# Second cross attention of a decoder kernel: two or four places for raw weight items

## The diff under test

`e_raw` becomes four places of 640 float32 per partition, at four separate addresses, each with a semaphore of its own (two of them taken over from the feed-forward stage, with a base count). Item q of every group goes to place q. Items 2 and 3 of group 0 are loaded once the last row copies of the causal attention have landed, as places 2 and 3 lie on its tiles; each later load waits for the low half of the item four earlier, where it waited for the one two earlier. The small load `f_tab` of the next stage, which shares an address with place 2, waits for the last low half.

```diff
-        e_raw = at("e_raw", 66, [2, ITEM], F32)
+        e_raw = [at(f"e_raw{i}", (66, 68.5, 180, 203)[i], [ITEM], F32) for i in range(4)]
-        e_in = [sem(f"e_in{i}") for i in range(2)]
+        e_in = [Again(sem("e_in0"), 0), Again(sem("e_in1"), 0), Again(c_up, STEPS), Again(c_gate, STEPS)]
         def sync_e(sp):
-            with sp.Fori(1, 24) as i:
-                for j in range(2):
-                    sp.wait_ge(e_wlo, 2 * i + j - 1)
-                    sp.dma_start(e_raw[:, j, :], io["we"][2 * i + j, :, :]).then_inc(e_in[j], 16)
+            for i in range(2):
+                sp.wait_ge(d_stack[i], stacked(B - 1, 2 + i))
+            for j in range(2, 4):
+                sp.dma_start(e_raw[j][:, :], io["we"][j]).then_inc(e_in[j].sem, 16)
+            with sp.Fori(1, 12) as i:
+                for j in range(4):
+                    sp.wait_ge(e_wlo, 4 * i + j - 3)
+                    sp.dma_start(e_raw[j][:, :], io["we"][4 * i + j, :, :]).then_inc(e_in[j].sem, 16)
         def scalar_item(act, group, q):
-            act.wait_ge(e_in[q % 2], 16 * (2 * group + q // 2 + 1))
+            act.wait_ge(e_in[q].sem, e_in[q].past(16 * (group + 1)))
             act.nop(nofuse=True)
-            nc.scalar.mul(ew[:, group % 2, 0, q, :], e_raw[:, q % 2, :], WS).then_inc(e_whi, 1)
+            nc.scalar.mul(ew[:, group % 2, 0, q, :], e_raw[q][:, :], WS).then_inc(e_whi, 1)
         def sync_f(sp):
+            sp.wait_ge(e_wlo, 4 * 12)
             sp.dma_start(f_tab[:, :], io["f_tab"]).then_inc(f_tab_in.sem, 16)
```

More of the change, by code:

```diff
@@ L1744, in sync_e_first @@
             for j in range(2):
-                sp.dma_start(e_raw[:, j, :], io["we"][j]).then_inc(e_in[j], 16)
+                sp.dma_start(e_raw[j][:, :], io["we"][j]).then_inc(e_in[j].sem, 16)
         def sync_e(sp):
-            with sp.Fori(1, 24) as i:
-                for j in range(2):
-                    sp.wait_ge(e_wlo, 2 * i + j - 1)
-                    sp.dma_start(e_raw[:, j, :], io["we"][2 * i + j, :, :]).then_inc(e_in[j], 16)
+            for i in range(2):
+                sp.wait_ge(d_stack[i], stacked(B - 1, 2 + i))
+            for j in range(2, 4):
+                sp.dma_start(e_raw[j][:, :], io["we"][j]).then_inc(e_in[j].sem, 16)
+            with sp.Fori(1, 12) as i:
+                for j in range(4):
+                    sp.wait_ge(e_wlo, 4 * i + j - 3)
+                    sp.dma_start(e_raw[j][:, :], io["we"][4 * i + j, :, :]).then_inc(e_in[j].sem, 16)
         def scalar_item(act, group, q):
-            act.wait_ge(e_in[q % 2], 16 * (2 * group + q // 2 + 1))
+            act.wait_ge(e_in[q].sem, e_in[q].past(16 * (group + 1)))
             act.nop(nofuse=True)
-            nc.scalar.mul(ew[:, group % 2, 0, q, :], e_raw[:, q % 2, :], WS).then_inc(e_whi, 1)
+            nc.scalar.mul(ew[:, group % 2, 0, q, :], e_raw[q][:, :], WS).then_inc(e_whi, 1)
         def vector_item(vec, group, q):
             vec.wait_ge(e_whi, 4 * group + q + 1)
-            nc.vector.scalar_tensor_tensor(out=ew[:, group % 2, 1, q, :], in0=e_raw[:, q % 2, :], scalar=WS,
+            nc.vector.scalar_tensor_tensor(out=ew[:, group % 2, 1, q, :], in0=e_raw[q][:, :], scalar=WS,
                                            in1=ew[:, group % 2, 0, q, :], op0=ALU.mult, op1=ALU.subtract)\
@@ L2259, in build @@
         y_in = [sem(f"y_in{b}") for b in range(B)]
-        y_second = [Again(e_in[0], 16 * 24), Again(e_in[1], 16 * 24), Again(d_stack[0], 12 * 16 * 2 * B), Again(d_stack[1], 12 * 16 * 2 * B)]
+        y_second = [Again(e_in[0].sem, 16 * 12), Again(e_in[1].sem, 16 * 12), Again(d_stack[0], 12 * 16 * 2 * B), Again(d_stack[1], 12 * 16 * 2 * B)]
         g_first = Again(t_cut, 12)
```

## The computation

```python
q_hk = (hidden_q @ Wq.T).reshape(B, S, 16, 128)
q_big = rope(einsum('bshk,hkq->bshq', q_hk, w_kc_q))       # width 384
kv_r = rope(kv_c)                                           # 64 keys, width 128
q_r = einsum('bshq,hqr->bhsr', q_big, W_qr)
k_r = einsum('bld,hdr->bhlr', kv_r, W_kr)
attn = softmax(einsum('bhsr,bhlr->bhsl', q_r, k_r))
ctx_c = einsum('bhsl,bld->bhsd', attn, kv_r)
ctx_lat = einsum('bhsd,hkd->bhsk', ctx_c, w_kc_kv)
out = ctx_lat.reshape(B, S, 2048) @ Wo.T
```

## The kernel as it stood

| what | before |
|---|---|
| median of 3 runs | 2208.81 us (2205.6 to 2212.79) |
| profiled execution, its own time | 2209.84 us |
| its span in the trace | 2208.0 us |
| TensorE (PE) busy | 1864.5 us, 84% |
| VectorE (DVE) busy | 1469.3 us, 67% |
| ScalarE (ACT) busy | 777.6 us, 35% |
| GpSimd (POOL) busy | 611.3 us, 28% |
| loads of raw items | 48 of 320 KB, median 2.9 us from issue to landing |

### Its profile

How to read it: one execution, slowest core, us unless ns; L and a number is a source line. 1 busy time by engine, 2 the same in 40 slices (tenths; PEclk the granted TensorE clock), 3 DMA queues, 4 the chain that set the end, 5 groups by cost and what they waited for, 6 DMA issues and landing times.

```text
span 2208.0 us, 31168 instructions
## 1 busy us (share of the span) xinstructions
PE 1864.5 (84%) x10980; PEld 933.3 (42%) x10980; DVE 1469.3 (67%) x2352; ACT 777.6 (35%) x1194; POOL 611.3 (28%) x419
## 2 busy tenths in 40 slices
PE   7998666669999998889888999999999588569970
PEld 3443433334444443455554444444444244435540
DVE  4557777768775343666666799999999644453328
ACT  3333344442233232545454232222222311424431
POOL 2200000008994012232221133333333000334433
PEclk9999898879999998999999999999999799679995
DMA  7322011122441000100000000000000203423324
GB/s 278 115 76 82 1 38 57 57 87 78 172 172 58 1 1 15 61 23 22 17 21 24 23 19 25 21 20 24 24 18 24 69 30 118 154 67 111 114 101 181
DMA packets 51597, 143.39 MB, mean 65 GB/s; under 512 B 8031, under 2 KB 15071, under 8 KB 47264
## 3 DMA queue, kind: packets, MB, share of 16 engines
q1 hardware_dynamic: 45248, 123.28, 16.2%
q0 software_dynamic: 6240, 18.62, 2.6%
HBM read 106.22 MB, written 31.20 MB: 62 GB/s over the span
## 4 chain that ended last, share of the span: by engine, by line
PE 48%; issue 22%; DVE 16%; POOL 6%; ACT 4%; DMA 2%; DVEq 0%; POOLq 0%; SPq 0%; ACTq 0%
PE banks L119 8%; PE banks L121 8%; PE banks L120 8%; POOL e_p L1769 6%; PE banks L951 4%; PE banks L949 4%; PE banks L1409 3%; PE banks L961 2%; PE banks L963 2%; DVE resid L151 1%; DVE bn_raw L140 1%; DVE d_nmax L1564 1%; PE banks L1306 1%; DVE ch_lo L1039 1%; PE banks L175 1%
## 5 line engine op out<-in xcount | busy, mean ns | idle before, releaser
L1769 POOL TENSOR_TENSOR e_p<-e_p,e_t 128x512 f32<-128x512 f32 x128 | 161.5, 1273 | 328.4 <-DVE e_t L2065 327.9
L949 PE MATMUL banks<-xT_hi,wc 128*128 128x512 f16 x512 | 195.3, 381 | 2.9 <-DVE c_hid L1034 1.9
L951 PE MATMUL banks<-xT_lo,wc 128*128 128x512 f16 x512 | 195.1, 381 | 0.0
L2057 DVE TENSOR_TENSOR e_p<-banks,e_cos 128x512 f32<-128x512 f32 x192 | 131.4, 685 | 13.7 <-PE banks L121 13.7
L2065 DVE TENSOR_TENSOR e_t<-banks,e_sin 128x512 f32<-128x512 f32 x192 | 131.4, 684 | 0.0
L1564 DVE TENSOR_REDUCE d_nmax<-banks 128x1 f32<-128x384 f32 (+1 forms) x192 | 88.7, 502 | 43.9 <-PE banks L1377 43.7
L505 POOL TENSOR_SCALAR raw<-raw 128x2048 f32<-128x2048 f32 (+2 forms) x8 | 26.8, 3350 | 317.2 <-DMA raw<-wd 279.2
L1039 DVE TENSOR_TENSOR ch_lo<-c_hid,ch_hi 128x512 f16<-128x512 f32 x64 | 84.2, 1315 | 43.8 <-ACT ch_hi L1005 43.8
L1034 DVE SCALAR_TENSOR_TENSOR c_hid<-banks,tern,c_silu 128x512 f32<-128x512 f32 x64 | 47.8, 747 | 97.1 <-PE banks L951 93.5
L1504 ACT ACTIVATE d_prob<-banks 128x512 f32<-128x512 f32 x160 | 93.7, 603 | 41.8 <-PE banks L1391 39.9
L961 PE MATMUL banks<-wc,ch_hi 128*128 128x512 f16 x256 | 97.1, 379 | 5.6 <-DVE ch_lo L1039 3.6
(11 more groups left out here) (383 smaller groups left out, 4958.9 us busy)
## 6 DMA issues: line engine op xcount, KB each, us to landing
raw<-wc SPq DMA_DIRECT2D x24, 1024.0 KB, 4.8
e_raw<-we SPq DMA_DIRECT2D x48, 320.0 KB, 2.9
p_raw<-wf SPq DMA_DIRECT2D x16, 768.0 KB, 5.6
wsplit<-p_cut SPq DMA_DIRECT2D x16, 768.0 KB, 4.0
f_w<-wsplit SPq DMA_DIRECT2D x16, 768.0 KB, 6.6
f_back<-ybuf SPq DMA_DIRECT2D x8, 1024.0 KB, 12.7
xT_raw<-xT SPq DMA_DIRECT2D x4, 1024.0 KB, 16.5
wa_raw<-wa SPq DMA_DIRECT2D x4, 1024.0 KB, 10.3
```

Of the source, the lines that this page charges most:

```text
L949: nc.tensor.matmul(banks[:, w, :], wc[:, KC * w + k, bass.ts(e, P)], xT_hi[:, k, bass.ts(b, S)], start=k == 0, stop=False)
L951: last = nc.tensor.matmul(banks[:, w, :], wc[:, KC * w + k, bass.ts(e, P)], xT_lo[:, k, bass.ts(b, S)], start=False, stop=k == KC - 1)
L1769: nc.gpsimd.tensor_tensor(e_p[:, a, c, :], e_p[:, a, c, :], e_t2[:, c, :], ALU.add)\
L2057: nc.vector.tensor_tensor(e_p[:, a, c, :], banks[:, c, :], e_cos[:, c, :], ALU.mult).then_inc(e_rot, 1)
```

## Timing with the edit

New time over old: 0.9969, so close to no change.

The changed kernel takes 2201.93 us (median of 9 runs, 2198.32 to 2205.77) against 2208.81 us (9 runs, 2203.0 to 2212.79). The ratio is 0.9969 with a 95% interval of 0.996 to 0.9979: faster by 6.9 us, 4.6 to 8.8 us by the interval. The execution profiled was the fastest of the nine, 2198.32 us by its own time, with a span of 2196.5 us; so a comparison of the two traces shows some microseconds more than the medians do.

The account below looks back on a forecast made before the run. VectorE was taken to pace the head products behind the loop, starting the last group at 1749.0 instead of 1761.43 us. With nothing from the main loop, 2208.8 - 12.4 = 2196.4 us; predicted 2196 us, range 2189 to 2203 us.

Parts of the forecast that it names:

- No gain in the main loop: Main loop: the change is worth nothing, as ScalarE's 12.7 us of raw-item waits all lie in the products behind it.
- 12.4 us saved in the head products behind the loop: Head products behind the loop: the last group starts at 1749.0 instead of 1761.43 us, 12.4 us less.
- VectorE as what sets the pace: Head products: VectorE's low halves, 5.6 us per group of four items, outlast the group's loads of about 4.7 us.
- two rounds of VectorE's work: Head products: after VectorE's first four low halves end at 1737.2 us, two rounds of 5.6 us end at 1748.4 us.
- TensorE's matmuls and the loads hidden beside them: Head products: per group, twelve matmuls at 0.43 us (5.2 us) and one load turn (about 4.7 us) fit beside VectorE.
- one load to be 3.27 us: Head products, later groups: 3.27 us of load within a turn of about 4.7 us, four items side by side.
- What follows hangs on these products and should move up whole: Everything behind the head products: starts earlier by the full saving, 2208.8 - 12.4 = 2196.4 us.
- its way to slower: Output stage, first batch: TensorE's low clock makes 96 output matmuls take 0.43 instead of 0.22 us, 20 us more; slower: 0.03.

## Looking back

### Why the prediction was right in the time and wrong in a step

The prediction was 2196 us, 2189 to 2203 us; the kernel took 2201.93 us, inside the range but at its upper end.

- **No gain in the main loop: right.** With four places in the loop, but the old wait for the 12 loads of the last three groups of items, which feed the head products behind the loop, the kernel took 2209.99 us beside 2209.81 us before.
- **12.4 us saved in the head products behind the loop: right, 12.7 us measured** (34.60 to 21.93 us from the first of these 16 products of weights to the output stage, which has the four batches of attention results). This is the cause of the gain: with the four places kept and only the old wait put back for those 12 loads, the stretch took 34.29 us. Before, five loads of a raw weight item, 3.0 to 3.3 us each, stood one behind the other on the chain of waits, each behind the low half that freed its place; after, the first group is there in advance and the later ones load four at a time. The length of a load agrees with the Trainium skill's page "SBUF — State Buffer", section "The DMA setup-cost knee": some 2 us fixed and the bytes at 436 GB/s, worked out from it an estimate of 2.75 us for 320 KB, where the changed kernel's trace has a median of 2.8 us from issue to landing.
- **VectorE as what sets the pace: only half.** The forecast had two rounds of VectorE's work, with TensorE's matmuls and the loads hidden beside them. In the changed kernel's trace the chain of the first round starts with TensorE's twelve matmuls, 5.3 us from 1731.98 us at 0.43 us each behind the first, and in the last round it was a load: 3.79 us on the chain, and ScalarE waited for it. The forecast took one load to be 3.27 us also when four run side by side; in the four traces with four places for every load, one or two loads of 3.7 to 4.5 us stand on the chain. The last products so started 11.8 us earlier relative to the first, not 12.4 us; they then ran faster, as the granted clock rose within them (0.43 to 0.23 us per matmul), which gave 0.9 us back. That 12.7 us came so close to 12.4 us is in part luck: these two misses all but cancel.
- **"What follows hangs on these products and should move up whole": wrong.** The output stage behind them grew from 121.9 to 124.9 us, in two traces alike. In its batches 1 and 2 the first 48 matmuls (the key products) took 7.07 and 6.68 us instead of 5.38 and 5.39 us, with a granted clock of 0.61 and 0.66 of full in their first 4 us (the lower level, 1.2 GHz, for most of them) where both batches had 1.00 before. Ahead of each TensorE stands idle for 2.95 us; in the kernel before the same gaps left the clock at full. With 13 extra matmuls in those gaps the stage took 122.1 us, and the change was then worth 11.0 us (2210.64 to 2199.61 us). The prediction did name a low clock in the output stage as its way to slower, but put it into the output matmuls of batch 0, for 20 us; it came in the key products of batches 1 and 2, for 3.0 us, and batch 0 kept its 5.39 us. That the time still fell inside the range owes to the range, not to this step. The Trainium skill's page "TensorE: Matmul & The Clock Gate", section "HAM oscillation — how this bites in real kernels", says that waits for a transfer between groups of matmuls, when long enough, throttle TensorE again, so that the next group starts cold, and advises to order the loop so that it stays warm. The changed kernel's trace agrees in that two batches behind a wait of 2.95 us ran slow; behind equal waits the kernel before kept its 5.38 and 5.39 us.
- **What stays open.** 12.7 us saved less 3.0 us given back is 9.7 us; the medians show 6.9 us, 4.6 to 8.8 us, and the changed kernel run once more 6.6 us, 4.4 to 9.5 us. The other 2.8 us were not located. The part behind the output stage takes 316.7 to 319.8 us in the eight traces of the two kernels and their variants, with no clear difference by the side of the change. The head products begin at 1730.8 to 1733.6 us in the three traces with two places in the loop and at 1732.0 to 1736.9 us in the five with four, 3.3 us later on average, which would be enough. But from the loop's first low half to the first head product it is 534.2 to 537.4 us with two places and 536.4 to 537.5 us with four, and the traces already lie 8.0 us apart (922.9 to 930.9 us) where the first raw item's load starts, ahead of every load that the change moves; and four places in the loop with the old loads behind it cost nothing in the median (2209.99 beside 2209.81 us). The kernel before, with its output stage held back by 1.2 us, missed the sum of its stretches by 3 to 4 us to the other side. So some or all of the 2.8 us may be scatter of whole runs; this is only argued, and that the shortfall came twice speaks against it.

### What to carry to other kernels

Where a small staging buffer is refilled in the loop and then in a burst, count its places by the burst: two places cost nothing at one item per unit of the loop, and 12.7 us behind it, where the items were needed four in a row and each waited for a place to come free. When a stretch on the critical path is shortened, what stands behind it need not simply move up: read the granted clock of the next stages stretch by stretch, and try whether filling a short idle gap of TensorE gives back what is missing.

### What the runs showed of the hardware that was not expected

Gaps of 2.95 us in TensorE's work, the same in both kernels, left the granted clock at full in one (48 matmuls in 5.38 us, 1.00 in their first 4 us) and brought the granted clock to the lower level for part of the next batch in the other (7.07 us, 0.61). There the matmuls turned slow 0.9 us into the batch behind one gap and were slow from the start behind the next. Holding the stage back by 1.2 us, with 12 extra matmuls ahead of it, brought the slow batches into the kernel that had none, with the same 7.07 and 6.67 us; holding it back by 2.4 us, with 15 extra matmuls, took them out of the other. So the length of a short gap alone did not decide what it cost here. The likeliest reading is that its place in time did, but the delay and the extra matmuls were not tried apart; counted from the start of the span that place is not, as two executions of one kernel that came 4.9 us apart to this work had the same slow batches.
